# Four graph layers on one core: who subtracts the low half of the adjacency in the second layer

### What is the reference?

```python
h = jnp.maximum(_layernorm(x), 0.0)
# second layer
type_sum_a = adj @ h; type_sum_b = adj @ h
attn_a = sigmoid(concatenate([type_sum_a, h], 1) @ Wa.T + ba)
attn_b = sigmoid(concatenate([type_sum_b, h], 1) @ Wb.T + bb)
hs = h @ W_sa
scores = (hs @ a_sa[0, :Hd])[:, None] + (hs @ a_sa[0, Hd:])[None, :]
e = where(adj != 0, exp(-leaky_relu(scores, 0.01)), 0.0)
x_a = (e / (sum(e, axis=1, keepdims=True) + 1e-05)) @ hs
x_b = adj @ (h @ W_gcnb) + b_gcnb
x = x + sigmoid(attn_a * x_a + attn_b * x_b)
```

### What does the change do?

From the ninth tile (`n` = 9, counted from 0) every low half of the adjacency is subtracted by GpSimd. Tiles 0 to 8 stay as they were: even ones on VectorE, odd ones on GpSimd. So the even tiles 10 to 32, twelve, move. GpSimd's signal counts its own tiles (four before the ninth, then every one), and TensorE waits for the matching count.

```diff
@@ gpsimd: adj_lo
-                pool.tensor_tensor(adj_ring(at[1], n), adj_tile_b(n), f(adj_ring(at[0], n)), ALU.subtract).then_inc(alo_odd, 1)
+                pool.tensor_tensor(adj_ring(at[1], n), adj_tile_b(n), f(adj_ring(at[0], n)), ALU.subtract).then_inc(alo_pool, 1)
@@ gpsimd: the loop
             for k in range(LEAD, NT + LEAD):
-                if k + 1 < NT and (k + 1) % 2:
+                if k + 1 < NT:
                     adj_lo(k + 1)
                 if k == 26:
                     norm(2, 0)
@@ vector: the loop
                 for gi in range(2):
                     if k == NB * gi + 19:
                         join(gi)
-                if k + 1 < NT and (k + 1) % 2 == 0:
-                    adj_lo(k + 1)
                 if m + 1 < NT:
                     e_lo_part(m + 1)
@@ tensor
+            def low_done(n):
+
+                if n > LEAD:
+                    pe.wait_ge(alo_pool, n - LEAD // 2)
+                else:
+                    pe.wait_ge(alo_pool if n % 2 else alo, n // 2 + 1)
+
             def aggregate_b(n):
...
-                weighted(n, XB_BANKS, at, g, W, lambda: pe.wait_ge(alo_odd if n % 2 else alo, n // 2 + 1),
+                weighted(n, XB_BANKS, at, g, W, lambda: low_done(n),
                          t2_set, rows_b).then_inc(xb_mm, 1)
```

More of the change, by code:

```diff
@@ L304, in graph_layers_kernel @@
         right_set, el_set, el_eps = sem("right_set"), sem("el_set"), sem("el_eps")
-        ahi, alo, alo_odd, xb_mm, xa_mm = sem("ahi"), sem("alo"), sem("alo_odd"), sem("xb_mm"), sem("xa_mm")
+        ahi, alo, alo_pool, xb_mm, xa_mm = sem("ahi"), sem("alo"), sem("alo_pool"), sem("xb_mm"), sem("xa_mm")
         masked, ramp_done, e_hi, e_f, e_lo = (sem(n) for n in ("masked", "ramp_done", "e_hi", "e_f", "e_lo"))
```

### What did one profiled run look like?

How to read it: one execution, slowest core, us unless ns; L and a number is a source line. 1 busy time by engine, 2 the same in 40 slices (tenths; PEclk the granted TensorE clock), 3 DMA queues, 4 the chain that set the end, 5 groups by cost and what they waited for, 6 DMA issues and landing times.

```text
span 391.9 us, 7759 instructions
## 1 busy us (share of the span) xinstructions
PE 381.4 (97%) x2647; PEld 354.3 (90%) x2647; DVE 337.5 (86%) x771; ACT 252.4 (64%) x531; POOL 120.2 (31%) x129
## 2 busy tenths in 40 slices
PE   7999999999999999999999999999999999989895
PEld 6888888999999899999999899999888898989894
DVE  6899899899895788998998979865897999898993
ACT  3553699889877476786698794245332476367872
POOL 1291000000110343423042011051010399469983
PEclk9999999999999999999999999999999999999988
DMA  7995000000000001000000000000000000010011
GB/s 247 376 381 183 0 0 3 2 0 2 1 3 0 2 1 55 2 3 0 3 1 2 2 2 0 2 3 2 0 3 0 0 3 2 0 55 1 2 54 37
DMA packets 10319, 13.99 MB, mean 36 GB/s; under 512 B 660, under 2 KB 7208, under 8 KB 10280
## 3 DMA queue, kind: packets, MB, share of 16 engines
q1 hardware_dynamic: 9736, 12.96, 9.6%
q10 hardware_dynamic: 544, 0.52, 0.4%
HBM read 12.10 MB, written 1.39 MB: 34 GB/s over the span
## 4 chain that ended last, share of the span: by engine, by line
PE 80%; issue 8%; POOL 6%; DVE 4%; ACT 1%; DVEq 0%; POOLq 0%
PE ps L1661 10%; PE ps L1656 10%; PE ps L1657 10%; PE ps L337 8%; PE ps L338 8%; PE ps L339 8%; PE ps L1570 4%; PE ps L1876 4%; PE ps L1877 4%; POOL raw_a L495 3%; PE ps L1906 2%; POOL raw_b L495 2%; PE ps L1531 2%; PE ps L1959 2%; PE ps L1951 1%
## 5 line engine op out<-in xcount | busy, mean ns | idle before, releaser
L1656 PE MATMUL ps<-v_hi,p_hi 128*128 128x258 f32 (+3 forms) x242 | 64.1, 295 | 0.3 <-DVE x_sb L1019 0.2
L404 POOL TENSOR_TENSOR mr_all<-mr_all,mhalf 128x4 f32<-128x4 f32 (+1 forms) x12 | 13.4, 1114 | 161.3 <-DVE mr_all L914 161.3
L1657 PE MATMUL ps<-v_lo,p_hi 128*128 128x258 f32 (+3 forms) x242 | 61.0, 282 | 0.0
L1656 PEld LDWEIGHTS ps<-v_hi,p_hi 128*128 128x128 f32 (+3 forms) x242 | 44.6, 184 | 2.4 <-issue 0.8
L1657 PEld LDWEIGHTS ps<-v_lo,p_hi 128*128 128x128 f32 (+3 forms) x242 | 44.7, 185 | 0.6
L1661 PE MATMUL ps<-v_hi,p_lo 128*128 128x258 f32 (+3 forms) x242 | 40.1, 284 | 0.8 <-DVE p_lo L1195 0.8
L1001 DVE TENSOR_TENSOR s_sb<-s_sb,ps 128x512 f32<-128x512 f32 (+3 forms) x63 | 38.5, 612 | 0.8 <-PE ps L1643 0.7
L445 POOL TENSOR_TENSOR mid_lo<-adjT_sb,mid_hi 128x512 fp32r<-128x512 f32 (+2 forms) x16 | 21.9, 1367 | 49.7 <-ACT mid_hi L690 49.7
L1661 PEld LDWEIGHTS ps<-v_hi,p_lo 128*128 128x128 f32 (+3 forms) x242 | 32.5, 185 | 1.4 <-DVE p_lo L1195 1.2
L1951 PE MATMUL ps<-big_hi,p_lo 128*128 128x256 f32 (+3 forms) x121 | 31.9, 294 | 0.3 <-ACT p_lo L867 0.3
L1656 PE MATMUL ps<-big_hi,mid_hi 128*128 128x258 f32 (+3 forms) x121 | 31.8, 294 | 0.0
(11 more groups left out here) (249 smaller groups left out, 1204.7 us busy)
## 6 DMA issues: line engine op xcount, KB each, us to landing
adjT_sb<-in_adjT_dram SPq DMA_DIRECT2D x1, 2816.0 KB, 16.5
adjT_sb<-in_adjT_dram SPq DMA_DIRECT2D x3, 768.0 KB, 8.9
adjT_sb<-in_adjT_dram SPq DMA_DIRECT2D x1, 1815.0 KB, 21.3
out_dram<-x_sb SPq DMA_DIRECT2D x10, 128.0 KB
x_sb<-in_x_dram SPq DMA_DIRECT2D x2, 256.0 KB, 3.6
x_sb<-in_x_dram SPq DMA_DIRECT2D x1, 512.0 KB, 3.9
adjT_sb<-in_adjT_dram SPq DMA_DIRECT2D x1, 512.0 KB, 11.1
rows_sb<-in_rows_dram SPq DMA_DIRECT2D x1, 385.0 KB, 11.2
```

Source lines behind the costliest of these rows:

```text
L1656: pe.matmul(out_ap, left_[0][0:k, n % RING, mine], right_[0][0:k, j, 0:cols_], start=(j == 0), stop=False)
L1657: pe.matmul(out_ap, left_[0][0:k, n % RING, mine], right_[1][0:k, j, 0:cols_], start=False, stop=False)
```

### How fast was the old version?

| | |
|---|---|
| time, median of 3 runs | 393.74 us (393.64 to 393.79) |
| the profiled execution's own time | 393.73 us |
| its span | 391.9 us |
| TensorE matmul (PE) busy | 381.4 us, 97% |
| VectorE (DVE) busy | 337.5 us, 86% |
| ScalarE (ACT) busy | 252.4 us, 64% |
| GpSimd (POOL) busy | 120.2 us, 31% |
| `adj_lo` on GpSimd (L445), 16 tiles | 21.9 us, 1367 ns each |
| `adj_lo` on VectorE (L1173), 17 tiles | 485 to 692 ns each, from 135.1 to 218.0 us |
| chain that ended last | PE 80%, issue 8%, POOL 6%, DVE 4% |

### What happened to the run time?

Change in run time: +0.45%.

The kernel with the change takes 395.51 us (395.19 to 395.59) against 393.74 us before: ratio 1.0045, 95% interval 1.0032 to 1.0057. The forecast was 393.3 us, in a range up to 394.3 us. The span of the profiled execution is 393.4 us against 391.9 us, 1.5 us longer; that execution, 395.19 us, was the shortest of the four.

The account below looks back on a forecast made before the run. The prediction took TensorE as the limit in the second layer, with a 1.03 us wait near its end shrinking to about 0.6. It summed 393.74 - 0.4 = 393.3 us, range 392.5 to 394.3.

Parts of the forecast that it names:

- where the end would gain, and how much: At the second layer's end, in VectorE's run from 214.55 to 224.97 us: one moved subtraction, tile 32, worth 0.41 us.
- The sum: TensorE's 1.03 us wait near the second layer's end becomes about 0.6; the end comes about 0.4 us earlier.
- that is a wash, and it is hidden: Over most of the second layer, each moved tile gives VectorE about 0.41 us, costs up to 0.58; TensorE is unaffected.
- Hidden: In the second layer, TensorE reads the weights' low half 1.27 us after VectorE finishes it, so VectorE's losses stay covered.
- A wash: VectorE, most of the second layer: a moved tile's 0.41 us gain roughly cancels its cost of up to 0.58 us.
- The rival that was named: After the first join the 1.27 us margin is used up, TensorE waits 1.2 us more: 394.9 us; slower, chance 0.16.

### Why was the prediction wrong?

**The main cause.** The change costs 1.77 us because GpSimd's added subtractions block VectorE for longer than VectorE's own subtractions took (5.7 us more on its other instructions between 154 and 188 us, 4.1 us of subtractions less). VectorE then comes late to two places where it releases PSUM banks: 1.61 us later to the sums behind the first eleven tiles, and 2.28 us later to the first join (1.0 us of it because TensorE itself was late by the first wait). TensorE took 1.04 and 1.26 us longer there; 0.41 us came back at the end of the layer and about 0.1 us at the second sums. With the twelve subtractions left out on both engines the kernel took 393.16 us, 0.41 us less than before: what was left of VectorE's order is no cause.

**Right: where the end would gain, and how much.** The prediction held that only one moved subtraction, that of tile 32, lies on the path that sets the end, in VectorE's run from the second join to TensorE's last wait, and that it is worth 0.41 us. The run from that join to the end of that wait was 10.42 us before and 10.01 us after. With only the tiles 22 to 32 moved the kernel took 393.33 us against 393.57 us: the gain of 0.24 us, which is not clear of noise, is 0.41 less 0.17 us lost at the second sums. The sum had the wait itself shrink from 1.03 to 0.6 us, and that was wrong: it is 0.99 us. TensorE came to it sooner, since a wait of 0.34 us for the high half of the weights, just ahead, was gone.

**Wrong: "that is a wash, and it is hidden".** The prediction held that over most of the layer a moved tile gives VectorE 0.41 us back and costs it up to 0.58 us, and that the difference does not reach TensorE, which at one tile read the low half of the weights 1.27 us after it was ready. This is the step that failed, on both counts.

- *Hidden.* The margin was taken at one reader only, the low half of the weights. VectorE has a second duty, the PSUM banks, which it must empty, or let ScalarE empty, once in eleven tiles before TensorE may go on. The first join started as soon as TensorE had finished (185.25 us, after VectorE's idle 1.04 us), so whatever delay outlasted this idle time went to TensorE in full. At the sums TensorE took the first bank 1.28 us after ScalarE had begun its copies; after the change, when it had to wait, 0.53 us after. So the slack there was about 0.75 us, and VectorE came 1.61 us later. The 1.04 and the 1.28 us stood in the timeline before. With tiles 10 and 12 alone moved, both ahead of the first sums, 1.12 us were lost; with tiles 14 to 20, 0.89 us, and the one new wait was at the join.
- *A wash.* The cost of a moved tile was read from one pair of instructions, a narrow GpSimd tile (330 columns) beside one weights' subtraction: 0.58 us. The wide tiles cost more: beside one, a ramp took 1.67 instead of 0.75 us, a mask 1.31 instead of 0.41 us, and a weights' subtraction that met two GpSimd subtractions in a row 2.90 instead of 0.68 us. A wide subtraction had cost VectorE 0.60 us.

**The rival that was named** (TensorE waits 1.2 us more after the first join, 394.9 us, 0.16 for slower) had the direction and the mechanism on VectorE, but the wrong place: it let TensorE run out of weights, behind the join. The margin it watched, from 1.27 us before, was 2.94 us after, and TensorE waited for banks instead. Its 394.9 us, too, lay above the range that was given.

**The neighbour's blocking as the Trainium skill tells it.** In the traces a weights' subtraction or a ramp of 512 columns that a GpSimd subtraction holds up ends 0.54 to 0.56 us after the GpSimd subtraction, and a mask 0.27 to 0.29 us after it, whenever they started. The Trainium skill, page "SBUF — State Buffer", section "Who interferes with whom", says that a VectorE instruction with two SBUF inputs contends with a GpSimd instruction that reads SBUF. The same page of the Trainium skill says, in "Summary: rules for kernel authors", that of two such instructions the second to issue blocks fully until the first finishes. This case's trace agrees for ramps and weights' subtractions, with one exception: the weights' subtraction that started at 156.44 us, before GpSimd's at 157.49 us, had to wait for that one as well (2.90 us). By the section "Who interferes with whom" of the Trainium skill a `tensor_scalar` in a two-port mode contends as well. The masks, 1.31 against 0.41 us, fit that; no row shows in which mode they ran.

**What stays open.** That it is the reading of SBUF by GpSimd and not another part of its subtraction was not tried; the runs show that the subtraction as a whole does it. Whether tile 32 alone, moved without the others, would make a gain that can be measured was not tried either.

### What carries over to other kernels?

Work moved from VectorE to GpSimd is not simply taken off VectorE: count for each moved instruction the time for which GpSimd's will hold VectorE up, take the wide shape for it (here about 0.9 us, against 0.60 us saved), and set it against what VectorE saves. Look for slack at every place where the slower engine releases something, above all the rare ones (a PSUM group emptied once in eleven tiles): an engine that is 1.3 us ahead at each tile can have less at the end of a group, here about 0.75 us at the sums and its own 1.04 us of idle time at the join. A move pays where the moved instruction lies on the path that sets the end and the other engine can do it while nobody is in its way; by the timeline here that was one tile of twelve.

### What did the runs show of the hardware that was not expected?

A VectorE instruction can be held by two GpSimd instructions in a row: the weights' subtraction that started at 156.44 us was passed by the GpSimd subtraction that began at 157.49 us, and took 2.90 us. With tiles 10 and 12 alone moved the same instruction took 2.92 us. And a mask, with one tensor read from SBUF and a constant, was stretched as much as the two-input instructions (0.41 to 1.31 us, 0.90 more; a ramp 0.92 more).
